# Redrawn step lists and 17 of 33 pairs of filling products left out, in a two-layer transformer kernel

## The diff under test

The kernel's functions stay as they are. The five lists name the same steps in another order, except that `TENSOR_ORDER` no longer has `busy:16` to `busy:32`. The first part of each list, where the fills are, is this; the rest of each is also permuted, mostly by a few places.

```diff
 SYNC_ORDER = steps("""
-shift0:0 load_w1 load_wout1 shift0:1 shift0:2 shift0:3 load_wqkv1 load_w2 proj1:0 proj1:1 proj1:2 proj1:3
+load_w1 shift0:0 shift0:1 shift0:2 shift0:3 load_wout1 load_w2 load_wqkv1 proj1:0 proj1:1 proj1:2 proj1:3
 TENSOR_ORDER = steps("""
-busy:0 busy:1 busy:2 busy:3 busy:4 busy:5 ada busy:6 normed0:0 busy:7 busy:8 busy:9 busy:10 busy:11 busy:12
-busy:13 qk0:0.0 busy:14 qk0:0.1 normed0:1 ada_rest busy:15 v0:0 v0:1 normed0:2 busy:16 qk0:1.0 qk0:1.1 busy:17
-flag gamma_rows turnq0:0.0 busy:18 turnk0:0.0 branch turnq0:0.1 turnk0:0.1 busy:32 gamma:0 max0:0.0 busy:24
-max0:0.1 busy:25 max0:0.2 gamma:1 busy:26 normed0:3 max0:0.3 busy:27 max0:0.4 busy:28 busy:29 max0:0.5 qk0:2.0
-qk0:2.1 max0:0.6 busy:30 turnq0:1.0 turnq0:1.1 busy:31 max0:0.7 busy:19 turnk0:1.0 busy:20 turnk0:1.1 shift0:0
-gamma:2 max0:1.0 busy:21 busy:22 max0:1.1 busy:23 max0:1.2 score0:0.0 score0:0.1 qk0:3.0 score0:0.2 max0:1.3
+busy:0 busy:1 busy:2 busy:3 busy:4 busy:5 busy:6 ada busy:7 normed0:0 busy:8 busy:9 busy:10 busy:11 busy:12
+busy:13 busy:14 busy:15 qk0:0.0 qk0:0.1 normed0:1 v0:0 ada_rest flag gamma_rows normed0:2 qk0:1.0 qk0:1.1 branch
+gamma:0 gamma:1 v0:1 turnk0:0.0 turnk0:0.1 turnq0:0.0 turnq0:0.1 normed0:3 max0:0.0 max0:0.1 max0:0.2 max0:0.3
+qk0:2.0 max0:0.4 max0:0.5 max0:0.6 qk0:2.1 turnk0:1.0 max0:0.7 turnk0:1.1 shift0:0 turnq0:1.0 turnq0:1.1 gamma:2
+max0:1.0 score0:0.0 max0:1.1 score0:0.1 max0:1.2 score0:0.2 score0:0.3 max0:1.3 value0:0.0 max0:1.4 score0:0.4
...
 VECTOR_ORDER = steps("""
-silu stats0:0 norm0:0 ada split_wqkv0:0 split_wqkv0:1 split0:0 stats0:1 head_scales qk0:0.0 norm0:1 stats0:2
-qk0:0.1 sums0:0 split0:1 norm0:2 ada_rest v0:0 stats0:3 v0:1 bias_count qk0:1.0 lo0:0.0 qk0:1.1 lo0:0.1 flag
-gamma_rows sums0:1 norm0:3 split0:2 max0:0.0 max0:0.1 max0:0.2 max0:0.3 max0:0.4 lo0:1.0 max0:0.5 lo0:1.1
+silu stats0:0 norm0:0 ada stats0:1 split_wqkv0:0 split0:0 split_wqkv0:1 norm0:1 head_scales stats0:2 qk0:0.0
+qk0:0.1 sums0:0 v0:0 bias_count norm0:2 split0:1 ada_rest flag gamma_rows stats0:3 qk0:1.0 qk0:1.1 lo0:0.0
+lo0:0.1 v0:1 norm0:3 split0:2 sums0:1 max0:0.0 max0:0.1 max0:0.2 max0:0.3 qk0:2.0 max0:0.4 max0:0.5 lo0:1.0
...
 SCALAR_ORDER = steps("""
-silu split_wqkv0:0 split_wqkv0:1 normed0:0 square0:0.0 head_scales square0:0.1 normed0:1 normed0:2 hi0:0.0
-hi0:0.1 square0:1.0 square0:1.1 turnq0:0.0 turnk0:0.0 turnq0:0.1 turnk0:0.1 gamma:0 gamma:1 normed0:3
+silu split_wqkv0:0 normed0:0 split_wqkv0:1 square0:0.0 square0:0.1 normed0:1 head_scales normed0:2 hi0:0.0
+hi0:0.1 gamma:0 square0:1.0 gamma:1 square0:1.1 turnk0:0.0 turnk0:0.1 turnq0:0.0 turnq0:0.1 normed0:3 hi0:1.0
...
 POOL_ORDER = steps("""
-const_sel const_v stats0:0 stats0:1 stats0:2 const_stack root0:0 unit0:0.0 unit0:0.1 stats0:3 root0:1 xbias0:0
-unit0:1.0 unit0:1.1 root0:2 unit0:2.0 unit0:2.1 mask root0:3 unit0:3.0 unit0:3.1 xbias1:0 key_scales xbias0:1
+const_stack const_sel stats0:0 stats0:1 key_scales stats0:2 const_v root0:0 unit0:0.0 unit0:0.1 mask stats0:3
+root0:1 unit0:1.0 xbias0:0 unit0:1.1 root0:2 unit0:2.0 unit0:2.1 root0:3 unit0:3.0 unit0:3.1 xbias1:0 stats1:0
...
```

More of the change, by code:

```diff
@@ L92 @@
-max0:0.1 busy:25 max0:0.2 gamma:1 busy:26 normed0:3 max0:0.3 busy:27 max0:0.4 busy:28 busy:29 max0:0.5 qk0:2.0
-qk0:2.1 max0:0.6 busy:30 turnq0:1.0 turnq0:1.1 busy:31 max0:0.7 busy:19 turnk0:1.0 busy:20 turnk0:1.1 shift0:0
-gamma:2 max0:1.0 busy:21 busy:22 max0:1.1 busy:23 max0:1.2 score0:0.0 score0:0.1 qk0:3.0 score0:0.2 max0:1.3
-value0:0.0 score0:0.3 max0:1.4 score0:0.4 qk0:3.1 score0:0.5 max0:1.5 value0:0.1 max0:1.6 score0:0.6 score0:0.7
-max0:1.7 value0:0.2 out0:0.0 turnq0:2.0 value0:0.3 shift0:1 turnk0:2.0 turnq0:2.1 gamma:3 turnk0:2.1 out0:0.1
@@ new lines @@
+gamma:0 gamma:1 v0:1 turnk0:0.0 turnk0:0.1 turnq0:0.0 turnq0:0.1 normed0:3 max0:0.0 max0:0.1 max0:0.2 max0:0.3
+qk0:2.0 max0:0.4 max0:0.5 max0:0.6 qk0:2.1 turnk0:1.0 max0:0.7 turnk0:1.1 shift0:0 turnq0:1.0 turnq0:1.1 gamma:2
+max0:1.0 score0:0.0 max0:1.1 score0:0.1 max0:1.2 score0:0.2 score0:0.3 max0:1.3 value0:0.0 max0:1.4 score0:0.4
+qk0:3.0 max0:1.5 score0:0.5 value0:0.1 max0:1.6 qk0:3.1 score0:0.6 max0:1.7 score0:0.7 turnq0:2.0 value0:0.2
+shift0:1 gamma:3 turnk0:2.0 turnk0:2.1 turnq0:2.1 out0:0.0 score0:1.0 max0:2.0 value0:0.3 max0:2.1 score0:1.1
@@ new lines @@
+score0:1.2 max0:2.2 score0:1.3 max0:2.3 score0:1.4 out0:0.1 score0:1.5 max0:2.4 value0:1.0 max0:2.5 value0:1.1
+max0:2.6 heads0:0 value0:1.2 max0:2.7 score0:1.6 score0:1.7 turnk0:3.0 turnq0:3.0 shift0:2 proj0:0 turnq0:3.1
+turnk0:3.1 out0:1.0 score0:2.0 score0:2.1 max0:3.0 value0:1.3 max0:3.1 v0:2 max0:3.2 score0:2.2 score0:2.3
+max0:3.3 out0:1.1 score0:2.4 score0:2.5 max0:3.4 value0:2.0 max0:3.5 value0:2.1 max0:3.6 score0:2.6 score0:2.7
+max0:3.7 heads0:1 value0:2.2 value0:2.3 shift0:3 out0:2.0 out0:2.1 proj0:1 heads0:2 normed1:0 score0:3.0
@@ new lines @@
+score0:3.1 v0:3 score0:3.2 score0:3.3 proj0:2 value0:3.0 score0:3.4 score0:3.5 value0:3.1 normed1:1 score0:3.6
+score0:3.7 fc1:0.0 out0:3.0 value0:3.2 value0:3.3 fc1:0.1 fc1:0.2 fc1:0.3 fc1:1.0 out0:3.1 fc1:1.1 heads0:3
+fc1:1.2 fc1:1.3 proj0:3 normed1:2 fc2:0 fc1:2.0 fc1:2.1 fc1:2.2 normed1:3 fc1:2.3 fc2:1 normed2:0 fc1:3.0
+fc1:3.1 fc1:3.2 qk1:0.0 fc1:3.3 qk1:0.1 fc2:2 normed2:1 fc2:3 turn1:0.0 qk1:1.0 turn1:0.1 qk1:1.1 normed2:2
+score1:0.0 v1:0 score1:0.1 v1:1 v1:2 qk1:2.0 qk1:2.1 turn1:1.0 turn1:1.1 turnp1:0.0 score1:1.0 turnp1:0.1
@@ L111 @@
+normed2:3 score1:1.1 value1:0 turninv1:0 qk1:3.0 qk1:3.1 turn1:2.0 turn1:2.1 v1:3 turnp1:1.0 score1:2.0 proj1:0
+turnp1:1.1 score1:2.1 turn1:3.0 turninv1:1 turn1:3.1 turnp1:2.0 score1:3.0 value1:1 turninv1:2 score1:3.1
+turnp1:2.1 turnp1:3.0 value1:2 turnp1:3.1 proj1:1 turninv1:3 value1:3 proj1:2 proj1:3
 """)
 VECTOR_ORDER = steps("""
-silu stats0:0 norm0:0 ada split_wqkv0:0 split_wqkv0:1 split0:0 stats0:1 head_scales qk0:0.0 norm0:1 stats0:2
-qk0:0.1 sums0:0 split0:1 norm0:2 ada_rest v0:0 stats0:3 v0:1 bias_count qk0:1.0 lo0:0.0 qk0:1.1 lo0:0.1 flag
@@ new lines @@
+lo0:0.1 v0:1 norm0:3 split0:2 sums0:1 max0:0.0 max0:0.1 max0:0.2 max0:0.3 qk0:2.0 max0:0.4 max0:0.5 lo0:1.0
+max0:0.6 qk0:2.1 lo0:1.1 max0:0.7 neg0:0 shift0:0 split0:3 sums0:2 max0:1.0 max0:1.1 max0:1.2 max0:1.3
+split_wproj max0:1.4 qk0:3.0 max0:1.5 lo0:2.0 max0:1.6 qk0:3.1 max0:1.7 neg0:1 lo0:2.1 shift0:1 sums0:3 out0:0.0
+max0:2.0 max0:2.1 max0:2.2 max0:2.3 out0:0.1 max0:2.4 max0:2.5 lo0:3.0 max0:2.6 heads0:0 max0:2.7 neg0:2
+shift0:2 lo0:3.1 proj0:0 stats1:0 out0:1.0 max0:3.0 max0:3.1 v0:2 max0:3.2 max0:3.3 out0:1.1 max0:3.4 max0:3.5
@@ new lines @@
+max0:3.6 max0:3.7 neg0:3 norm1:0 heads0:1 shift0:3 out0:2.0 out0:2.1 proj0:1 heads0:2 stats1:1 v0:3 split1:0
+norm1:1 proj0:2 out0:3.0 split1:1 stats1:2 gelu:0.0 out0:3.1 gelu:0.1 gelu:0.2 heads0:3 gelu:0.3 norm1:2
+gelu:1.0 proj0:3 stats1:3 gelu:1.1 split1:2 gelu:1.2 gelu:1.3 norm1:3 fc2:0 gelu:2.0 gelu:2.1 split1:3 gelu:2.2
+norm2:0 fc2:1 split2:0 gelu:2.3 gelu:3.0 gelu:3.1 gelu:3.2 norm2:1 rsums1:0 rope:0.0 gelu:3.3 rope:0.1 split2:1
+fc2:2 fc2:3 norm2:2 rsums1:1 max1:0.0 split2:2 max1:0.1 rope:1.0 rope:1.1 inv1:0.0 norm2:3 inv1:0.1 turnp1:0.0
@@ L130 @@
+rsums1:2 max1:1.0 turnp1:0.1 split2:3 rope:2.0 rope:2.1 heads1_scaled:0 max1:1.1 inv1:1.0 rsums1:3 rope:3.0
+turnp1:1.0 max1:2.0 rope:3.1 inv1:1.1 proj1:0 inv1:2.0 turnp1:1.1 max1:2.1 inv1:2.1 max1:3.0 turnp1:2.0
+heads1_scaled:1 max1:3.1 turnp1:2.1 turnp1:3.0 inv1:3.0 heads1_scaled:2 inv1:3.1 turnp1:3.1 proj1:1
+heads1_scaled:3 proj1:2 proj1:3
 """)
 SCALAR_ORDER = steps("""
-silu split_wqkv0:0 split_wqkv0:1 normed0:0 square0:0.0 head_scales square0:0.1 normed0:1 normed0:2 hi0:0.0
-hi0:0.1 square0:1.0 square0:1.1 turnq0:0.0 turnk0:0.0 turnq0:0.1 turnk0:0.1 gamma:0 gamma:1 normed0:3
@@ L135 @@
[L135 to L149, removed]
@@ L150 @@
-exp1:3.0 turninv1:2 exp1:3.1 turnp1:3.0 spread1:3.0 turnp1:3.1 spread1:3.1 turninv1:3
+silu split_wqkv0:0 normed0:0 split_wqkv0:1 square0:0.0 square0:0.1 normed0:1 head_scales normed0:2 hi0:0.0
+hi0:0.1 gamma:0 square0:1.0 gamma:1 square0:1.1 turnk0:0.0 turnk0:0.1 turnq0:0.0 turnq0:0.1 normed0:3 hi0:1.0
+hi0:1.1 turnk0:1.0 square0:2.0 square0:2.1 turnk0:1.1 turnq0:1.0 turnq0:1.1 gamma:2 split_wproj score0:0.0
+score0:0.1 score0:0.2 score0:0.3 score0:0.4 hi0:2.0 score0:0.5 hi0:2.1 take0:0.0 square0:3.0 score0:0.6
@@ new lines @@
+score0:0.7 turnq0:2.0 square0:3.1 gamma:3 turnk0:2.0 turnk0:2.1 turnq0:2.1 score0:1.0 take0:0.1 score0:1.1
+score0:1.2 score0:1.3 hi0:3.0 score0:1.4 score0:1.5 take0:1.0 heads0:0 hi0:3.1 turnk0:3.0 turnq0:3.0 score0:1.6
+score0:1.7 turnq0:3.1 turnk0:3.1 score0:2.0 score0:2.1 take0:1.1 score0:2.2 score0:2.3 split_w1 score0:2.4
+score0:2.5 take0:2.0 score0:2.6 score0:2.7 heads0:1 take0:2.1 heads0:2 score0:3.0 score0:3.1 normed1:0
+score0:3.2 score0:3.3 score0:3.4 score0:3.5 normed1:1 take0:3.0 score0:3.6 score0:3.7 fc1:0.0 split_w2 fc1:0.1
@@ new lines @@
+gelu:0.0 fc1:0.2 take0:3.1 fc1:0.3 fc1:1.0 gelu:0.1 gelu:0.2 fc1:1.1 heads0:3 gelu:0.3 fc1:1.2 fc1:1.3 gelu:1.0
```

(16 more changed lines are left out.)

## What the kernel has to compute

```python
def reference(x, cond, ...):                    # x 4 x 256 x 256, float32
    # block 0: 16 heads of 16, adaptive layer norm, MLP
    gamma1, gamma2, scale1, scale2, shift1, shift2 = ada(silu(cond))
    a = ln(x) * (scale1 + 1) + shift1
    q, k, v = split(a @ Wqkv.T + bias)
    qn, kn = q / norm(q) * sm, k / norm(k)       # sm one number for each head
    x = x + (softmax(qn @ kn.T + attn_bias) @ v @ Wproj.T + bproj) * gamma1
    h = gelu_tanh((ln(x) * (scale2 + 1) + shift2) @ Wfc1.T + bfc1)
    x = x + (h @ Wfc2.T + bfc2) * gamma2
    # block 1: 4 heads of 64, RMS norm, cosine scores, rotary embedding
    q, k, v = split(rms_norm(x, cond @ norm_w.T + 1) @ qkv_w.T)
    q, k = rope(cosine_scale(q, k))
    return x + softmax(where(mask, q @ k.T, -1e30)) @ v @ out_w.T
```

## Baseline

| | |
|---|---|
| median of 3 runs | 239.0 us (238.54 to 239.06) |
| profiled execution, span | 236.6 us |
| TensorE products busy | 226.2 us (96%), 1776 |
| VectorE busy | 174.2 us (74%), 366 |
| ScalarE busy | 156.9 us (66%), 323 |
| GpSimd busy | 116.6 us (49%), 202 |
| TensorE on the chain that ended last | 73% of the span |

### One profiled run, no edit

How to read it: one execution, slowest core, us unless ns; L and a number is a source line. 1 busy time by engine, 2 the same in 40 slices (tenths; PEclk the granted TensorE clock), 3 DMA queues, 4 the chain that set the end, 5 groups by cost and what they waited for, 6 DMA issues and landing times.

```text
span 236.6 us, 4944 instructions
## 1 busy us (share of the span) xinstructions
PE 226.2 (96%) x1776; PEld 174.6 (74%) x1776; DVE 174.2 (74%) x366; ACT 156.9 (66%) x323; POOL 116.6 (49%) x202
## 2 busy tenths in 40 slices
PE   6999999999999999999999999999999989999994
PEld 2689574675666668558679999999996866767673
DVE  3689798998986996999483876478756859585543
ACT  2421783674999889675897838769228876877930
POOL 7237638259106505953549211767636877782000
PEclk9997999999999999999999999999999999999999
DMA  6980000005000000005300000000000000000112
GB/s 214 326 320 3 1 0 4 1 0 200 30 0 8 0 4 6 3 0 195 123 4 0 3 0 1 3 0 3 0 1 3 0 1 0 3 1 7 41 44 94
DMA packets 3642, 9.76 MB, mean 41 GB/s; under 512 B 536, under 2 KB 920, under 8 KB 3360
## 3 DMA queue, kind: packets, MB, share of 16 engines
q1 hardware_dynamic: 3616, 9.41, 11.1%
HBM read 8.23 MB, written 1.05 MB: 39 GB/s over the span
## 4 chain that ended last, share of the span: by engine, by line
PE 73%; POOL 9%; DVE 7%; ACT 4%; issue 4%; POOLq 1%; ACTq 0%; DVEq 0%
PE ring L864 13%; PE ring L858 11%; PE ring L859 10%; PE ring L860 10%; PE psx L997 7%; PE pv L967 5%; PE ring L921 5%; PE ring L1167 3%; DVE nm L1248 3%; PE psx L947 3%; POOL qn L553 2%; PE pv L1156 2%; POOL rn L500 2%; POOL nt L499 1%; PE ring L871 1%
## 5 line engine op out<-in xcount | busy, mean ns | idle before, releaser
L1248 DVE TENSOR_REDUCE nm<-ring 128x2 f32<-128x512 f32 x64 | 40.2, 684 | 3.4 <-PE ring L921 2.6
L643 ACT ACTIVATE ps<-psx 128x1024 f32<-128x1024 f32 x32 | 31.2, 1024 | 6.1 <-PE psx L947 6.0
L858 PE MATMUL ring<-wqkv_hi,xm_hi 128*128 128x512 f32 (+1 forms) x64 | 24.3, 380 | 0.1
L497 POOL TENSOR_TENSOR nt<-ss,rn 128x64 f32<-128x64 f32 (+1 forms) x24 | 7.4, 310 | 30.4 <-DVE rn L1212 29.2
L859 PE MATMUL ring<-wqkv_lo,xm_hi 128*128 128x512 f32 (+1 forms) x64 | 22.3, 348 | 0.0
L860 PE MATMUL ring<-wqkv_hi,xm_lo 128*128 128x512 f32 (+1 forms) x64 | 22.2, 347 | 0.0
L997 PE MATMUL psx<-ident_b 128*128 128x512 bf16 x66 | 19.5, 415 | 2.0 <-POOL ones L479 2.0
L921 PE MATMUL ring<-kstk,qstk 64*128 64x256 f32 x128 | 18.3, 323 | 1.6 <-DVE nm L1248 1.4
L921 PEld LDWEIGHTS ring<-kstk,qstk 64*128 64x128 f32 x128 | 11.7, 184 | 10.5 <-DVE nm L1248 6.2
L858 PE MATMUL ring<-xm_hi,w_sb 128*128 128x256 f32 x64 | 18.6, 291 | 0.1
L860 PE MATMUL ring<-xm_hi,w_sb 128*128 128x256 f32 x64 | 18.1, 283 | 0.0
(11 more groups left out here) (193 smaller groups left out, 660.9 us busy)
## 6 DMA issues: line engine op xcount, KB each, us to landing
stage_a<-in_wada SPq DMA_DIRECT2D x3, 512.0 KB, 7.8
xs<-in_x SPq DMA_DIRECT2D x4, 256.0 KB, 6.8
stage_a<-in_wfc SPq DMA_DIRECT2D x1, 1024.0 KB, 5.0
stage_b<-in_wfc SPq DMA_DIRECT2D x1, 1024.0 KB, 7.4
out<-x SPq DMA_DIRECT2D x4, 256.0 KB, 2.1
stage_b<-in_wqkv SPq DMA_DIRECT2D x1, 768.0 KB, 5.3
stage_a<-in_wqkv SPq DMA_DIRECT2D x1, 768.0 KB, 4.3
row<-in_rows SPq DMA_DIRECT2D x1, 394.0 KB, 7.1
```

The lines of the kernel that those rows point to most:

```text
L643: a.activation(ps[:, n % 4], psx[:, n % 2], ACT.Exp).then_inc(exp_done, 1)
L858: mm(dst, lhs[0], rhs[0], start=start, stop=False)
L1248: v.tensor_reduce(nm[:, :, par, p], bank(key).rearrange("p (q n) -> p q n", q=TB), AX.X, ALU.max, negate=True).then_inc(ring_dve, 1)
```

## Expected

The prediction took TensorE and VectorE to set the pace in turns where the fills are cut. From 239.0 us it took off 2.0 us for fills and about zero past 60 us: 237.0 us, range 233.0 to 241.0 us.

## Timing with the edit

Change in run time: +3.2%.

The changed kernel takes 246.08 us (median of 4 executions, 244.38 to 247.41) against 238.77 us (237.87 to 239.06) before: a ratio of 1.0318, with a 95% interval of 1.0263 to 1.0372. It is 7.3 us slower. The profiled execution took 247.41 us and its span is 245.6 us, so it is the slowest of the four; the spans of the others are 242.6 to 245.2 us.

The account below looks back on a forecast made before the run.

Parts of the forecast that it names:

- Some 6 us of filling products are removable, capped at 3.3 us by VectorE, of which 2 us are taken.: Where fills are cut: about 6 us of TensorE products removable, VectorE's 3.3 us idle from 30 to 60 us caps it, 2 us taken.
- The strongest way to the other side is the clock, lower for about 10 us of the 40, with an end near 242 us.: Rival, where fills are cut: clock lower for about 10 us costs TensorE up to 5 us, ending near 242; slower 0.29.
- The new list has the rest of the adaptive products and the gamma rows in one run without a fill.: Adaptive step on TensorE: remaining products and gamma rows run together without fills, so the clock might fall; no separate size.
- Past 60 us the lists differ in local swaps that sum to about zero, give or take 2 us.: After 60 us: mostly local swaps between the same operations, expected to sum to about zero, uncertain by 2 us either way.

## Afterwards

### Why the prediction was wrong

The changed kernel is 7.3 us slower (246.08 against 238.77 us). There are two causes of like size, each shown by itself in otherwise old lists. Leaving the 17 pairs of filling products out drops TensorE's clock in the early stages and costs 4.1 us alone (242.40 against 238.30 us). The second half of the new lists, from the MLP's first products on, costs 4.5 us alone (242.85 us, with the old first half and all fills). The causes don't simply add: together they give 1.3 us less than their sum.

The forecast was 237.0 us, a gain of 2.0 us. Its steps:

- **Some 6 us of filling products are removable, capped at 3.3 us by VectorE, of which 2 us are taken.** This is the step that failed first. It priced the fills as work and left out what they hold up. The row maxima stayed at 683 ns each and 34 products did go; but with the fills alone left out the granted clock from 30 to 40, 40 to 50 and 50 to 60 us was 0.81, 0.68 and 0.83 instead of 1.00, and the last score of block 0 came at 122.8 us instead of 118.9 us. In the changed kernel the second and third passes of the products of 512 columns took about 0.63 instead of 0.39 us each from 30 to 60 us. The term was +3.9 us at that mark, not -2. With the fills put back into the new lists the clock was at 1.00 and the last score at 118.8 us, so in either order the fills make this part of the loss.
- **The strongest way to the other side is the clock, lower for about 10 us of the 40, with an end near 242 us.** That mechanism is what happened, and with the fills alone left out the kernel took 242.40 us. That the figures agree is partly luck: the three clocks above make about 14 us at the lower level from 30 to 60 us, an estimate from the stretches, and none of the 2 us that this sum still counted as won was seen. It was named as the rival, and slower as a whole was given 0.29. A row pointed to it: the clock had fallen to 0.72 from 18 to 24 us behind a run of four-column products, while fills stood between many of the later small products. That early fall is not in every execution, though: in two traces of other kernels with the same first lists the clock was 1.00 from 18 to 24 us.
- **The new list has the rest of the adaptive products and the gamma rows in one run without a fill.** This came out as named: the four products of the gamma rows, 1.88 us before, took 3.41 us at the clock's lower level (0.50 from 22 to 24 us).
- **Past 60 us the lists differ in local swaps that sum to about zero, give or take 2 us.** This failed by more than its bound: 4.5 us. The swaps are local in each list, but a swap decides which operations of two engines meet and which wait ends last. Behind the last score TensorE waits 3.8 us in the changed kernel's trace and 1.8 us before, and the end is late. First, GpSimd's subtraction that makes the low part of block 1's weight, one step earlier on GpSimd and released eight places earlier by ScalarE, started 3.6 us earlier (145.62 against 149.26 us), although TensorE was 4.5 us late by then. It met a pair of subtractions of VectorE, which took 3.48 us instead of 1.29 us, and a normalisation, 1.69 instead of 0.73 us; TensorE stood for 1.79 us behind them. Second, TensorE waited 0.9 us for ScalarE's copy of a transposed block, where the old order has another wait of 0.8 us for ScalarE. Third, the last store ended 4.1 us behind VectorE's last operation instead of 2.5 us. The second wait and the late end stand in all five traces with the new second half and in none of the five with the old one.

The collision is a cause by experiment: in the old lists that move alone cost 2.7 us (241.17 us). It is no defect that can be taken out by itself. Moved back in the new second half, the weight's subtraction met VectorE's next operations, TensorE stood for 1.41 us there, and the time was 242.44 us, no resolved gain over 242.85 us. A second weight's subtraction, that of the MLP's second weight, mattered in the kernel made of the old first and the new second half: with both moved back it took 241.16 us, and with both moved in the old lists the kernel took 242.90 us. In the changed kernel it is not a cause, since its order on GpSimd differs there and TensorE loses only 0.18 us behind it.

Some things are open. Why the last store lands later in the new order was not tried, nor which steps move the wait for ScalarE. Nor was the place of VectorE's normalisations, which stand behind more of the gelu's steps. How the causes combine is open as well: the fills put back into the new lists gained 4.6 us at the last score, but 1.3 us by medians, which the intervals don't resolve (244.77 us). That kernel is also 1.9 us slower than the one with the old first half, all fills and the new second half, a difference that the intervals do resolve: the new first half costs something too. The clock may be part of that. In that run's trace it fell to 0.84 and 0.82 from 145 to 155 us around a wait of 1.80 us, and not in the changed kernel's trace around a wait of 1.79 us.

### What to carry to other kernels

A product that computes nothing may be paying for the clock of its neighbours: price it by the granted clock of the stretch without it, not by its busy time. When lists of several engines are redrawn, look for wide GpSimd operations and ask what VectorE does beside them; the total busy time of VectorE at an unchanged count of instructions (174.2 us before, 178.0 us after, 178.1 us with the new second half alone, 174.4 us with only the fills left out) shows such a meeting at a glance. It does not show the price, which depends on what the delayed result holds back, and moving one operation away can bring the next collision to the front. When kernels are mixed from two orders to find a loss, check that the mixed one doesn't lose at a place where neither of the two does.
